# Routing positions from group totals and a 0/1 matrix, and another order of setup work, in a vision block with attention and experts

**Trace summary.** One profiled execution on the slowest core, in us unless ns is written; L12 is line 12 of the kernel. 1 busy time (PEld: TensorE's weight loads), 2 busy tenths in 40 slices (PEclk: granted clock), 3 DMA queues, 4 the chain that ended last, 5 costly groups with the idle time before them and its releaser, 6 DMA issues.

```text
span 582.6 us, 13622 instructions
## 1 busy us (share of the span) xinstructions
PE 518.6 (89%) x4841; PEld 476.1 (82%) x4841; DVE 429.8 (74%) x1029; ACT 262.5 (45%) x438; POOL 219.3 (38%) x207
## 2 busy tenths in 40 slices
PE   2999687999999999999998856778999999999982
PEld 2989587989999999999996642548999999999982
DVE  7879957587787787787786576638777876886853
ACT  1223433344354453453452137219458467477450
POOL 0356520101201202202200123067778878776564
PEclk9999888999999999999999678779999999999997
DMA  8898626211211211211211059016647637547250
GB/s 202 184 220 244 178 49 147 51 37 21 55 36 18 54 36 18 54 34 20 54 32 26 1 139 254 1 37 176 144 104 155 143 82 175 116 93 161 27 170 32
DMA packets 61901, 55.02 MB, mean 94 GB/s; under 512 B 29090, under 2 KB 52450, under 8 KB 61068
## 3 DMA queue, kind: packets, MB, share of 16 engines
q1 hardware_dynamic: 52716, 45.99, 31.1%
q0 software_dynamic: 9152, 8.59, 8.6%
HBM read 39.28 MB, written 18.27 MB: 99 GB/s over the span
## 4 chain that ended last, share of the span: by engine, by line
PE 54%; DVE 14%; ACT 9%; issue 8%; SPq 5%; DMA 4%; POOL 2%; DVEq 2%; POOLq 1%; ACTq 0%
PE PS L1052 8%; PE PS L712 7%; PE PS L754 7%; PE PS L737 5%; PE PS L1050 4%; PE PS L728 3%; PE PS L745 3%; PE PS L762 3%; ACT hTh L1249 3%; PE PS L746 2%; PE PS L747 2%; DVE hTl L1786 2%; DVE wide L1463 2%; ACT b2w L1255 2%; PE PS L720 2%
## 5 line engine op out<-in xcount | busy, mean ns | idle before, releaser
L1861 POOL TENSOR_TENSOR rs<-ve,nhalf 111x1 f32<-111x1 f32 (+2 forms) x39 | 26.4, 678 | 248.5 <-DVE ve L1483 176.1
L2002 POOL DMA_INDIRECT running_sums<-ye,gid x42 | 74.0, 1761 | 30.9 <-DVE ye L1810 22.0
L1052 PE MATMUL PS<-w2hl,hTh 128*128 128x384 f32 (+1 forms) x288 | 82.7, 357 | 0.0
L1050 PE MATMUL PS<-w2hl,hTl 128*128 128x192 f32 (+1 forms) x288 | 73.4, 255 | 3.7 <-DVE hTl L1786 3.7
L1976 POOL DMA_INDIRECT xe<-routed_rows,gid x48 | 53.4, 1112 | 41.2 <-DVE gid L1751 27.0
L1050 PEld LDWEIGHTS PS<-w2hl,hTl 128*128 128x128 f32 (+1 forms) x288 | 53.7, 186 | 6.0 <-issue 5.3
L1027 PE MATMUL PS<-xeT,w1h 128*128 128x370 f32 x252 | 56.0, 330 | 0.0
L1052 PEld LDWEIGHTS PS<-w2hl,hTh 128*128 128x128 f32 (+1 forms) x288 | 52.9, 184 | 0.5
L1786 DVE TENSOR_TENSOR hTl<-hf,hTh 128x740 fp32r<-128x740 f32 x42 | 39.0, 928 | 18.8 <-ACT hTh L1249 17.8
L712 PE MATMUL PS<-xT,wh 128*128 128x222 f32 x264 | 46.5, 286 | 2.6 <-DVE xT L1412 2.6
L1027 PEld LDWEIGHTS PS<-xeT,w1h 128*128 128x128 f32 x252 | 44.2, 188 | 0.0
(11 more groups left out here) (247 smaller groups left out, 1248.9 us busy)
## 6 DMA issues: line engine op xcount, KB each, us to landing
wide<-x SPq DMA_DIRECT2D x24, 288.0 KB, 9.3
w1r<-L_ffn_W SPq DMA_DIRECT2D x16, 384.0 KB
rel_scores<-wide SPq DMA_DIRECT2D x66, 73.0 KB
w2r<-L_ffn_W SPq DMA_DIRECT2D x8, 576.0 KB, 4.4
w1r<-L_ffn_W SPq DMA_DIRECT2D x16, 192.0 KB
wide<-rel_scores SPq DMA_DIRECT2D x22, 111.0 KB, 2.3
out<-running_sums SPq DMA_DIRECT2D x1, 1776.0 KB, 7.8
h_tokens<-narrow SPq DMA_DIRECT2D x24, 72.0 KB, 3.3
```

The costliest lines, as they stand in the source:

```text
L1050: pe.matmul(PS[0:n, bank, 0:D], hTl[:, c, at], w2hl[:, c, 0, :], start=(c == 0), stop=False, skip_group_check=True)
L1052: last = pe.matmul(PS[0:n, bank, 0:2 * D], hTh[:, c, at], both(w2hl[:, c, :, :]), start=False, stop=(c == HC - 1), skip_group_check=True)
L2002: p_.indirect_dma_start(sums, at, ye[0:r, e % 2, n, :], None, bounds_check=B * T + NT * 128 - 1, oob_is_err=True, compute_op=ALU.add).then ...
```

**Timings so far.**

| what | value |
|---|---|
| time of the profiled execution | 584.48 us |
| its span in the trace | 582.6 us |
| TensorE / VectorE / ScalarE / GpSimd busy | 518.6 / 429.8 / 262.5 / 219.3 us |
| chain that ended last, by engine | TensorE 54%, VectorE 14%, ScalarE 9%, issue 8% |
[...]
| granted TensorE clock, 71.8 to 77.2 us (first projection) | 0.50 |
| granted TensorE clock, 89 to 94 us, then 98 to 104 us (step 1) | 1.00, then 0.50 |
| granted TensorE clock, 363 to 366 us (the prefix products) | 0.70 |

**Computes.**

```python
priority = w[:, 0]
order = jnp.argsort(-priority)
e_ids = topi[order].reshape(T * K)
...
oh = jax.nn.one_hot(e_ids, E, dtype=jnp.int32)
pos = (jnp.cumsum(oh, axis=0) * oh).sum(-1) - 1
keep = pos < cap
slot = jnp.where(keep, e_ids * cap + pos, E * cap)
buf = jnp.zeros((E * cap + 1, C), xf.dtype).at[slot].set(xf[tok_rep])
```

**Modification.** The group totals of each class are taken by three one-column products into columns, copied to BF16, and multiplied, broadcast, with a 0/1 matrix of earlier groups, in the same accumulation as the triangular product; the matrix also puts the "equal" class behind the "above" class. The matrix is made by VectorE in attention step 1. The five position operations become two, and one multiply of the routing runs in another order of its axes. The fillers that follow are 24 and not 20. `TB` is 3. The first low halves, the copy of the output weights and the token codes stand in another order; `first_setup` holds what stood between step(0) and step(1) on VectorE. The rows `valid` are computed after the slot table.

```diff
+TB = -(-NG * 2 * E // 128)
...
# TensorE, step 0
                 project(0, 0, 1, s_qp)
+                if not before_:
+                    pe.wait_ge(s_wh, 2)
+                    pe.wait_ge(s_wl, 2)
                 project(0, H * K, 2, s_kp)
...
-            pe.wait_ge(s_wh, 2)
-            pe.wait_ge(s_wl, 2)
+            pe.wait_ge(s_wh, 1)
+            pe.wait_ge(s_wl, 1)
             step(0)
...
# TensorE, routing
-            for g in range(NG):
-                one = ab[:, g:g + 1, :, :].rearrange("p a c e -> p a (c e)")
-                last = pe.matmul(PS[0:G, 7, (g + 1) * width:(NG + 1) * width].rearrange("p (a c) -> p a c", c=width),
-                                 onesb[:, :], bc(one, [G, NG - g, width]), start=False, stop=True,
-                                 skip_group_check=True)
+            ab2 = ab[:, :, :, :].rearrange("p g c e -> p (g c e)")
+            for b_ in range(TB):
+                n = min(128, NG * width - 128 * b_)
+                last = pe.matmul(PS[0:n, 2, b_:b_ + 1], ab2[:, 128 * b_:128 * b_ + n], onesb[:, :],
+                                 start=(b_ == 0), stop=True, skip_group_check=True)
+            last.then_inc(s_tot, 1)
+            pe.wait_ge(s_totb, 1)
+            pe.wait_ge(s_earlier, 1)
+            for b_ in range(TB):
+                n = min(128, NG * width - 128 * b_)
+                last = pe.matmul(PS[0:G, 7, 0:NG * width], bc(totals[0:n, b_:b_ + 1], [n, G]),
+                                 earlier[0:n, b_, :, :].rearrange("p g c -> p (g c)"),
+                                 start=False, stop=(b_ == TB - 1), skip_group_check=True)
             last.then_inc(s_pre, 1)
-            keep_warm(20, 1)
+            keep_warm(24, 1)
...
             pe.wait_ge(s_gid, 1)
+            pe.wait_ge(s_tabr, 1)
             keep_warm(10, 7)
...
# ScalarE: the copy woh moves from after step(0) into it
                     outputs(s - 1, 0)
+                else:
+                    act.wait_ge(s_wo, 16)
+                    nc.scalar.copy(woh[:, :, :], wo[:, :, :]).then_inc(s_woh, 1)
                 values(s, 0)
...
# VectorE
+            def earlier_groups():
+                part_class, part_group = part_of[:, 1:2], part_of[:, 0:1]
+                v.tensor_scalar(col_same[:, 0, :], col_class[:, 0:2 * E], part_class, None, ALU.is_equal)
+                v.tensor_scalar(col_same[:, 1, E:2 * E], col_class[:, 0:E], part_class, None, ALU.is_equal)
+                dve.drain()
+                here = lambda b_: earlier[:, b_, :, :]
+                for b_ in range(TB):
+                    v.tensor_scalar(here(b_), bc(col_group[:, :].rearrange("p (g a) -> p g a", a=1), [128, NG, 2 * E]), part_group, float(8 * b_), ALU.subtract, ALU.is_gt)
+                dve.drain()
+                for b_ in range(TB):
+                    v.tensor_tensor(here(b_), here(b_), bc(col_same[:, 0:1, :], [128, NG, 2 * E]), ALU.mult)
+                dve.drain()
+                for b_ in range(TB):
+                    last = v.tensor_tensor(here(b_), here(b_), bc(col_same[:, 1:2, :], [128, NG, 2 * E]), ALU.add)
+                last.then_inc(s_earlier, 1)
+            def first_setup():
+                dve.wait_ge(s_woh, 1)
+                v.tensor_tensor(wol[:, :, :], wo[:, :, :], woh[:, :, :].bitcast(F32), ALU.subtract).then_inc(s_wol, 1)
...
...
                 if not final:
                     ln1_var(s + 1)
+                if is_step(s, 1):
+                    earlier_groups()
...
+                    else:
+                        first_setup()
                     rows_low(s + 1)
...
+            rows_low(0)
             qkv_low(1)
-            rows_low(0)
...
             v.tensor_tensor(ab[:, :, 1, :], mp[:, :, :], t3, ALU.is_equal).then_inc(s_ab, 1)
+            dve.wait_ge(s_tot, 1)
+            v.tensor_copy(totals[:, :], PS[:, 2, 0:TB]).then_inc(s_totb, 1)
             dve.wait_ge(s_pre, 1)
-            pre = PS[0:G, 7, 0:(NG + 1) * 2 * E].rearrange("p (g c e) -> p g c e", g=NG + 1, c=2)
-            v.tensor_scalar(na[:, :], pre[:, NG, 0, :], -FAR, None, ALU.add)
-            ch(v.scalar_tensor_tensor(posx[:, :, :], pre[:, 0:NG, 0, :], -FAR, ab[:, :, 0, :], ALU.add, ALU.mult))
-            ch(v.tensor_tensor(posy[:, :, :], pre[:, 0:NG, 1, :],
-                               bc(na[:, :].rearrange("p (a e) -> p a e", a=1), [G, NG, E]), ALU.add))
-            ch(v.tensor_tensor(posy[:, :, :], posy[:, :, :], ab[:, :, 1, :], ALU.mult))
-            ch(v.tensor_tensor(pos[:, :, :], posx[:, :, :], posy[:, :, :], ALU.add))
+            pre = PS[0:G, 7, 0:NG * 2 * E].rearrange("p (g c e) -> p g c e", g=NG, c=2)
+            ch(v.scalar_tensor_tensor(placed[:, :, :, :], pre, -FAR, ab[:, :, :, :], ALU.add, ALU.mult))
+            ch(v.tensor_tensor(pos[:, :, :], placed[:, :, 0, :], placed[:, :, 1, :], ALU.add))
...
-            ch(v.tensor_tensor(ohv[:, :, :].rearrange("p n (k g) -> p k g n", k=2),
-                               ohq[:, :, :].rearrange("p (k g) n -> p k g n", k=2),
-                               bc(tokc[:, :].rearrange("p (a g b) -> p a g b", a=1, b=1), [G, 2, NG, NT]), ALU.mult))
+            ch(v.tensor_tensor(ohv[:, :, :].rearrange("p n (k g) -> p n k g", k=2),
+                               ohq[:, :, :].rearrange("p (k g) n -> p n k g", k=2),
+                               bc(tokc[:, :].rearrange("p (a b g) -> p a b g", a=1, b=1), [G, NT, 2, NG]), ALU.mult))
```

More of the change, by code:

```diff
@@ L204, in build @@
         ab = piece(G, NG * 2 * E, BF16).rearrange("p (a b c) -> p a b c", a=NG, b=2)
-        na = piece(G, E)
-        posx = piece(G, NG * E).rearrange("p (a b) -> p a b", a=NG)
-        posy = piece(G, NG * E).rearrange("p (a b) -> p a b", a=NG)
+        placed = piece(G, NG * 2 * E).rearrange("p (a c b) -> p a c b", a=NG, c=2)
         pos = piece(G, NG * E).rearrange("p (a b) -> p a b", a=NG)
@@ L274, in build @@
         upperb = early("upperb", [G, G], BF16)
-        onesb = early("onesb", [G, G], BF16)
+        onesb = early("onesb", [G, 1], BF16)
+        col_group = early("col_group", [128, NG])
+        col_class = early("col_class", [128, 3 * E])
+        col_same = early("col_same", [128, 2, 2 * E])
+        earlier = early("earlier", [128, TB, NG, 2 * E], BF16)
+        totals = early("totals", [128, TB], BF16)
         narrow_stage = ExitStack()
@@ L413, in build @@
         s_ab = sem("kept_classes_ready")
+        s_tot = sem("kept_totals_psum")
+        s_totb = sem("kept_totals_ready")
+        s_earlier = sem("earlier_groups_ready")
         s_pre = sem("kept_before_psum")
@@ L418, in build @@
         s_gid = sem("slot_table_ready")
+        s_tabr = sem("slot_table_read")
         s_xs = sem("routed_rows_stored")
@@ L1194, in _ @@
             step(0)
-            act.wait_ge(s_wo, 16)
-            nc.scalar.copy(woh[:, :, :], wo[:, :, :]).then_inc(s_woh, 1)
             step(1)
@@ L1493, in gate_input @@
                                     ALU.subtract, ALU.mult).then_inc(s_xr[g], 1)
+            def earlier_groups():
[16 more added lines that the diff above has]
+                v.tensor_tensor(wol[:, :, :], wo[:, :, :], woh[:, :, :].bitcast(F32), ALU.subtract).then_inc(s_wol, 1)
+                v.tensor_copy(upperb[:, :], upper[:, :])
+                ch(v.tensor_scalar(tokp[:, :], tok[:, :], float(FOLD), None, ALU.is_ge))
+                ch(v.scalar_tensor_tensor(tokc[:, :], tok[:, :], 2.0, tokp[:, :], ALU.mult, ALU.mult))
+                ch(v.scalar_tensor_tensor(tokc[:, :], tokp[:, :], FOLD - 2.0, tokc[:, :], ALU.mult, ALU.subtract))
+                ch(v.tensor_tensor(tokc[:, :], tokc[:, :], tok[:, :], ALU.add))
+                ch(v.scalar_tensor_tensor(tokc[:, :], tokc[:, :], 1.0, real[:, :], ALU.add, ALU.mult))
             def step(s):
@@ L1668, in _ @@
             step(0)
[L1669 to L1676, removed]
             step(1)
@@ L1747, in _ @@
                                    ALU.is_equal, ALU.mult)
-            v.tensor_scalar(valid[:, :, :].rearrange("p e n -> p (e n)"), tab, 0.0, None, ALU.not_equal)
             ch(v.scalar_tensor_tensor(tid[:, :], tneg[:, :], 2.0, tab, ALU.mult, ALU.add))
@@ L1752, in _ @@
                             ).then_inc(s_gid, 1)
+            v.tensor_scalar(valid[:, :, :].rearrange("p e n -> p (e n)"), tab, 0.0, None, ALU.not_equal
+                            ).then_inc(s_tabr, 1)
             def w1_low(e):
@@ L1865, in _ @@
                     allow_small_or_imprecise_dtypes=True)
+            p_.iota(col_group[:, :], [[1, NG]], base=0, channel_multiplier=0,
+                    allow_small_or_imprecise_dtypes=True)
+            p_.iota(col_class[:, :], [[1, 3 * E]], base=0, channel_multiplier=0,
+                    allow_small_or_imprecise_dtypes=True)
+            p_.memset(col_same[:, 1, 0:E], 0.0)
             p_.iota(slot_no[:, :, :], [[0, E], [128, NT]], base=B * T + 1, channel_multiplier=1,
```

**Forecast.** A dependent chain was taken to bind in both serial stretches, with no engine full. Terms 1.4 + 2.8 - 1.2 + 1 + 1.3 + 0.7 + 0.9 + 2 gave 8.9 us, 8 expected: 579.5 us, between 575 and 584.5.

**Outcome.** Change in run time: -1.4%.

The changed kernel takes 576.71 us (median of 4 runs, 576.4 to 578.6) beside 586.3 us before (584.92 to 587.62): a ratio of 0.9861, with a 95% interval of 0.9831 to 0.9892. The ratio is an estimate from the fast runs of both kernels together and not the quotient of these two medians, which is 0.984. The profiled span, from the first to the last instruction of one traced execution, went from 582.6 to 574.3 us, 8.3 us less.

The account below looks back on a forecast made before the run.

Parts of the forecast that it names:

- hide behind the transfers of scores: Whole kernel: some of the 8.9 us summed saving would not show, leaving 8 us expected.
- First projection 1.4 us earlier: First attention steps: VectorE's low rows moved ahead of the second low-weight piece let projection start about 1.4 us earlier.
- Block off the chain, 2.8 us: Between steps 0 and 1: moving VectorE's output-weight lows and token codes elsewhere takes 2.8 us off the chain.
- block fits into the idle wait: VectorE's output-weight lows and token codes fit into a 4.9 us idle wait before the row transpose.
- Matrix shows 1.2 us: Step 1: eleven VectorE operations, about 5 us, placed where VectorE idles 3.71 us, cost about 1.2 us.
- Clock in step 1, about 1 us: TensorE's 2.7 us hole before the relative scores closes and the 0.50 clock lasts less long, saving about 1 us.
- Prefix products, 1.3 us: Routing: three one-column sums, a copy and three 352-column products replace 22 prefix matmuls of 2.91 us, saving 1.3 us.
- Position operations 0.7: Routing: five position operations become two, saving 0.7 us.
- code multiply 0.9: Routing: the 264-element multiply, written contiguously, takes 0.45 us and not 1.33, saving 0.9 us.
- Table products at full clock, 2 us: Routing: four more fillers and an earlier start close TensorE's gap; 44 table matmuls take about 3 us, not 5.17.

Follow-up runs that it names:

- the first series: Changed kernel with five added series of 44 products behind the table products; this one reads both operands at a step of 88 bytes, as the table does: 5.15 us.

**Why the prediction was right in the sum, and where a step of it failed.**

The forecast was 579.5 us from 575 to 584.5, against 587.59; measured were 576.71 against 586.3, a ratio of 0.9861 (0.9831 to 0.9892). The profiled span fell by 8.3 us; the sum in the forecast was 8.9, cut to 8 for what would hide behind the transfers of scores. From the scores of step 2 to the last step every traced kernel took 208.1 to 208.2 us, so nothing was given back there.

The main cause is the order of work in the first attention steps; the group totals that give the change its name bring little in net. Taken from the images' arrival to the scores of step 2, attention's start became 1.42 + 3.65 = 5.07 us shorter although it also builds the matrix of earlier groups. In a kernel with the new order, the 22 prefix products back and no matrix, the same stretch is 6.94 us shorter than before: that is the new order by itself, the clock's part included. With the block of output-weight lows and token codes alone put back between steps 0 and 1, the stretch from the first projection to the scores of step 2 grew by 3.26 us (whole time 581.06 us, ratio 0.9911, 0.9880 to 0.9941). With the first low rows alone put back, attention's start grew by 0.9 us (579.2 us, 0.9888, 0.9851 to 0.9925). The two do not add up to 6.94: with the block put back, for one, the wait for the matrix shrank by 1.41 us. The rest was not separated. The intervals of these times touch that of the changed kernel, and single runs were no longer than the changed kernel's 576.4 to 578.6 us (576.12 and 576.76 us of ten with the block put back, 576.77 and 578.21 of four with the rows put back), so the stages of the traces, one of each kernel, carry the verdict. With the prefix products back and no matrix, the stretch from the first projection to the scores of step 2 was 1.98 us shorter and routing 2.75 us longer than in the changed kernel: 0.77 us in net for the group totals. In that trace the prefix products ran at a lower clock than before (0.54 and 0.70); by the rows of before and of the changed kernel the net is 1.77 + 0.71 - 1.98 = 0.50 us.

Point by point:

- **First projection 1.4 us earlier.** Measured 1.42 (8.13 to 6.71 us from the second last time that VectorE reads tokens out of TensorE's results). The forecast let all of it pass on. With the first low rows alone put back, the projection came 1.41 us later but the scores of step 2 only 0.91: the projection itself then took 0.48 us longer, and 0.97 us came back, the time by which VectorE is late for the next low rows in the changed kernel, as its block still runs when ScalarE's copy for them is there.
- **Block off the chain, 2.8 us.** The scores of step 1 came 2.97 us nearer to the projection (19.96 to 16.99), which looks like the forecast, but with the block alone put back they stood at 19.07: 2.08 us are the block's. The other 0.89 are the first projection's, which took 6.43 us and not 7.30 (6.41 with the block put back), at a mean granted clock of 0.73 and not 0.62; no term of the forecast has this. Why the clock was better there was not tested. The claim that the block fits into the idle wait was almost so: it ran 0.9 us past the end of that wait, one small operation on 22 elements taking 1.00 us, which took 0.17 before.
- **Matrix shows 1.2 us.** It takes 4.3 us (5 were forecast) and costs 1.98, as TensorE reached the place where it waits earlier than forecast: it idled 1.74 us.
- **Clock in step 1, about 1 us.** The three groups of products behind the relative scores took 3.39 us at a clock of 1.00 and not 6.05 at 0.50, 2.66 us less: the forecast had it too small. With the block alone put back they took 6.05 us again, at a clock of 0.50. That the gain stayed rests on luck: where fillers kept the clock up with the block put back, it fell behind the matrix's wait instead, and 1.56 us were lost there.
- **Prefix products, 1.3 us.** From the second comparison of the kept classes to the first position operation it took 3.53 us before (362.70 to 366.23) and 1.76 us with the group totals (357.31 to 359.07): 1.77 us less.
- **Position operations 0.7, code multiply 0.9.** Measured 0.71 for the first, and 0.71 for the second, which was put at 0.45 us and took 0.62, not 1.33, for 264 elements.
- **Table products at full clock, 2 us: this step failed.** TensorE's gap of 3.6 us ahead of them did close, to 0.40 us, and the clock did stand at 1.00 for the first half, but the 44 products took 5.18 us after 5.17. They were not paced by the clock: in the changed kernel 24 took 2.70 us at 1.00 and 22 took 2.50 us at a mean of 0.56. In added series at a clock of 1.00 a product took 117 ns as laid out, 117 with contiguous weights, 66 with contiguous moving rows and 29 with both: the 48 moving columns, read at a step of 88 bytes, set the pace. The forecast took the low clock that stood beside the slow products for their cause. What it is in a read at such a step that costs time was not shown.
- **Not in the forecast.** The faster first projection, 0.89 us, stands above. Routing lost 0.24 us between the table and the gather: 0.43 us of issue now stand ahead of the row numbers, less some of the valid rows' time, which now comes later. That idle time is in the traces of the kernels with the group totals and in neither of the two with the 22 prefix products; its cause stays open. And the last attention step with the search took 0.98 us less, which is no work of the change: across seven traces that stretch ran from 34.4 to 38.5 us, with the granted clock at 1.00 or 0.50 over the same products.

So the sum came out near because its errors cancelled. What came short was 2.0 us of the table, 0.8 of the matrix, 0.7 of the block, 0.2 of the code multiply and 0.2 ahead of the gather; what came on top was 1.7 of the clock in step 1, 0.9 of the clock in the first projection, 0.5 of the prefix products, and chance at the end of attention (0.98), of which the images' later arrival took 0.65 back. Left open: how much of step 1's clock gain would stay in another run, and the gain of a contiguous table, which no kernel here made in the real chain.

**What to carry to other kernels.**

Before counting on a better clock, check that the slow products slow down and speed up with it elsewhere: here 44 products of 48 columns took 5.17 us at a clock of 0.50 and 5.15 us at 1.00, and 2.92 us once their moving rows were contiguous. Work parked between two pipeline steps cost twice here, 2.08 us for itself and 2.66 us for the clock that fell behind the hole which it opened in the next engine. Putting it into a wait that existed already was worth more (3.26 us) than replacing 22 products by 3, less the matrix that this needs (0.5 to 0.8 us). When a stage without any edit differs by more than the effect that is sought, cut the span at events and compare stages.

**What the runs showed of the hardware.**

- Strided 16-bit reads by TensorE: 2.3 to 2.5 ns a moving column at a step of 88 bytes. 44 products of 48 columns took 5.17 us at a mean granted clock of 0.50 before the change, and 5.18 us at 0.69 (the table) and 5.15 us at 1.00 (the first series) in the kernel with the added series. It was 29 ns for a whole product of 128 weight columns and 48 moving columns when both are contiguous.
- On VectorE, 264 elements a partition took 1.33 us with the 16-bit result written at a step of 88 bytes, and 0.62 us with the result contiguous and a 32-bit operand read at a step instead; the order of the axes changed with it, so the step's part alone is not shown.
- After a wait of 1.74 us ahead of the second output product of step 1, TensorE's granted clock stayed at 1.00 in the changed kernel (107.5 to 109.4 us) and fell, to a mean of 0.54 (110.1 to 112 us), in the kernel that had the block put back and 13 wide fillers ahead of the relative scores. With the block alone put back, after a stretch with 0.54 us of work in 3.2 us, it fell to 0.50 (98 to 104 us).
